# Sixteen-head attention in two layers of a decoder: tiled scores and mixes, one straight program instead of a loop over four groups

**Trace summary.** How to read it: one execution, slowest core, us unless ns; L and a number is a source line. 1 busy time by engine, 2 the same in 40 slices (tenths; PEclk the granted TensorE clock), 3 DMA queues, 4 the chain that set the end, 5 groups by cost and what they waited for, 6 DMA issues and landing times. The chain is left out here.

```text
span 4680.1 us, 87071 instructions
## 1 busy us (share of the span) xinstructions
PE 3747.2 (80%) x35812; PEld 2426.2 (52%) x35812; DVE 2746.6 (59%) x5604; ACT 1750.3 (37%) x2978; POOL 853.1 (18%) x789
## 2 busy tenths in 40 slices
PE   7876887786988877579888788788888487978887
PEld 4543445454455444346656656556556354545555
DVE  6776755677244555531566566656556466766754
ACT  4433333343223333222343434334334244444432
POOL 2210000000024343200121111112112032322310
PEclk9986888897988886689899899899898699999988
DMA  1000000001010000100100000000000200000000
GB/s 56 0 31 11 0 12 0 28 4 45 0 55 0 0 27 0 63 0 0 42 2 3 2 3 2 2 3 2 2 3 2 102 1 0 0 0 0 0 0 18
DMA packets 15528, 61.33 MB, mean 13 GB/s; under 512 B 544, under 2 KB 11296, under 8 KB 13600
## 3 DMA queue, kind: packets, MB, share of 16 engines
q1 hardware_dynamic: 15264, 57.37, 3.2%
HBM read 55.27 MB, written 2.10 MB: 12 GB/s over the span
## 5 line engine op out<-in xcount | busy, mean ns | idle before, releaser
L2766 PE MATMUL bank<-l_xnT,weights_odd 128*128 128x512 f32 x512 | 247.9, 632 | 15.8 <-ACT l_qk_heads L2890 8.4
L1531 POOL TENSOR_TENSOR l_q_rotated<-l_q_rotated,l_q_rotation_part 128x512 f32<-128x512 f32 x32 | 40.0, 1272 | 1159.3 <-DVE l_q_rotation_part L1494 1158.7
L2851 POOL TENSOR_TENSOR l_halves_swapped<-l_halves_swapped,constants 128x512 f32<-128x512 f32 x128 | 147.7, 1154 | 388.8 <-ACT l_halves_swapped L2883 388.8
L354 POOL TENSOR_TENSOR l_att_probs<-l_att_probs,l_att_max 128x512 f32<-128x512 f32 x128 | 133.2, 1041 | 399.7 <-DVE l_att_max L326 399.7
L281 PEld LDWEIGHTS bank<-constants,l_att_probs 128*128 128x128 f32 x832 | 96.4, 144 | 180.3 <-ACT l_att_probs L380 85.2
L281 PE MATMUL bank<-constants,l_att_probs 128*128 128x128 f32 x832 | 136.4, 288 | 61.6 <-DVE l_att_probs L312 38.9
L380 ACT ACTIVATE l_att_probs<-l_att_probs 128x512 f32<-128x512 f32 x208 | 131.4, 632 | 145.1 <-POOL l_att_probs L354 108.4
L2538 ACT COPY l_off_diag_y_then_z<-bank 128x512 f32<-128x512 f32 x80 | 46.9, 586 | 365.9 <-PE bank L2271 300.4
L370 ACT COPY l_att_probsT<-bank 128x512 f32<-128x512 f32 x208 | 120.8, 581 | 150.5 <-PE bank L281 149.9
L2766 PEld LDWEIGHTS bank<-l_xnT,weights_odd 128*128 128x128 f32 x512 | 100.1, 203 | 137.5 <-issue 105.3
L2439 DVE TENSOR_TENSOR l_invT_blocks<-l_invT_blocks,bank 128x512 f32<-128x512 f32 x64 | 44.0, 688 | 215.8 <-PE bank L2282 215.8
(11 more groups left out here) (474 smaller groups left out, 9497.9 us busy)
## 6 DMA issues: line engine op xcount, KB each, us to landing
weights_odd<-in_weights_dram SPq DMA_DIRECT2D x1, 7314.0 KB, 20.4
weights_odd<-in_weights_dram SPq DMA_DIRECT2D x1, 7248.5 KB, 19.8
weights_even<-in_weights_dram SPq DMA_DIRECT2D x1, 4618.0 KB, 13.8
weights_even<-in_weights_dram SPq DMA_DIRECT2D x1, 4608.0 KB, 13.6
weights_odd<-in_ctx_dram SPq DMA_DIRECT2D x2, 2048.0 KB, 11.9
weights_even<-in_weights_dram SPq DMA_DIRECT2D x1, 3468.0 KB, 10.8
weights_even<-in_weights_dram SPq DMA_DIRECT2D x1, 3072.0 KB, 10.3
weights_odd<-in_weights_dram SPq DMA_DIRECT2D x1, 2132.0 KB, 8.6
```

Source lines behind the costliest of these rows:

```text
L354: pool.tensor_tensor(v, v, self.mx[:, u % R, :].unsqueeze(2).broadcast_to([P, 4, P]), ALU.subtract).then_inc(s.shifted, 1)
L2766: last = pe.matmul(out, a, b, start=(k == 0), stop=(k == KC - 1))
L2851: pool.tensor_tensor(by_seq(sw[:, n % 2, :]), by_seq(sw[:, n % 2, :]), table("rope128_sin"), ALU.mult).then_inc(s.rot_sin, 1)
```

**Old kernel.**

| | before |
|---|---|
| time, median of 3 runs | 4688.72 us (4684.4 to 4695.53) |
| the profiled execution's own time | 4682.29 us |
| its span | 4680.1 us |
| TensorE matmul busy (PE) | 3747.2 us, 80% |
| TensorE weight load busy (PEld) | 2426.2 us, 52% |
| VectorE busy (DVE) | 2746.6 us, 59% |
| ScalarE busy (ACT) | 1750.3 us, 37% |
| GpSimd busy (POOL) | 853.1 us, 18% |
| granted TensorE clock, mean | 0.876 of full speed |

**Computes.**

```python
# sublayer 0: q, k, v = split of norm(x) @ w_qkv
q = q / sqrt(16)
scores = jnp.einsum('bqhd,bkhd->bhqk', q, k)
scores = jnp.where(causal_mask[None, None], scores, NEG)
attn = jax.nn.softmax(scores, axis=-1)
out = jnp.einsum('bhqk,bkhd->bqhd', attn, v).reshape(b, s, HIDDEN)
return out @ w_out
# sublayer 4: Q from norm(x), K and V from a context of 128 positions per sequence, each with a bias; no mask
scores = jnp.einsum('bhsd,bhtd->bhst', Q, K) * scale
attn = jax.nn.softmax(scores, axis=-1)
ctx = jnp.einsum('bhst,bhtd->bhsd', attn, V).transpose(0, 2, 1, 3).reshape(B, S, D_MODEL)
return ctx @ Wo.T + bo
```

**Change tried.** Both layers become one straight program over 64 units. The preparation of group g+1 is cut into 8 steps, each through the one bank 5, and put between the units of group g; q, k, v and the context are double-buffered. The score matmuls contract 32 rows (two heads, the other zeroed in one of 2 copies of k instead of 8) in row tiles of TensorE; two row tiles with two banks make two units. v is padded to 32 columns per head, and a pair of units is mixed by matmuls of 32 output rows, in column tiles, so that the result is already transposed; matmuls with a matrix of ones in the same form replace VectorE's sums. VectorE takes the reciprocal of a 128x128 block and multiplies once per pair. The transposes of the output and their copies go; the columns of v and the rows of the output weights are permuted on the host. The transposed probabilities have one bank (4) instead of two.

```diff
+    parity, ones_half, ident = C["parity16"], C.split("ones_half", 2), C["ident"]
+    RING, UNITS, PREP, SLOTS = 4, 4 * B, 8, (0, 2, 3, 4, 6, 8, 10, 12)
+    LAST = UNITS + 8 + 2
...
+            return stack.enter_context(core.sbuf(name, shape, F32))
+        xnT, qT, kT = sb("xnT", [P, KC, GT]), sb("qT", [P, 2, KC, GT]), sb("kT_by_parity", [P, 2, KC, 2, GT])
+        v = sb("v_padded", [P, 2, GB, 2, 8, 32])
+        sm, pT, mx = sb("probs", [P, RING, BANK]), sb("probsT", [P, 4, BANK]), sb("max", [P, RING, 4])
+        rsum, oT = sb("sums_inverse_t", [P, 2, P]), sb("oT", [P, 2, D])
...
+            ctxT = sb("ctxT", [P, 2, KC, GT])
+            bk_by = sb("bk_by_parity", [P, KC, 2])
+        T, stage = core.bank[4], core.bank[5]
...
+        def prepared_at(t):
+            return (t // 16 + 1, SLOTS.index(t % 16)) if t % 16 in SLOTS and 0 <= t < UNITS - 16 else (0, None)
+        with nc.Block(no_gpsimd_drain=True) as block:
             @block.tensor
             def _(pe):
...
+                def prepare(g, i):
+                    n, e = PREP * g + i, g % 2
+                    source = ctxT[:, e] if cross else xnT
+                    if n:
...
+                    if i < 2:
+                        for j in range(GB):
...
+                            last = pe.transpose(stage[:, j * P:(j + 1) * P], norm.xn[:, j, i * P:(i + 1) * P], ident)
+                    elif i < 6:
+                        w, src, c = (wq, xnT, i - 2) if i < 4 else (wk, source, i - 4)
+                        if cross and i == 4:
...
                         for k in range(KC):
...
+                            last = pe.matmul(stage[:, :], w[:, k, c * P:(c + 1) * P], src[:, k, :], start=(k == 0),
+                                             stop=(k == KC - 1))
+                    else:
+                        for j in (2 * (i - 6), 2 * (i - 6) + 1):
+                            for k in range(KC):
+                                last = pe.matmul(stage[:, (j % 2) * D:(j % 2 + 1) * D], source[:, k, j * P:(j + 1) * P],
+                                                 wv[:, k, :], start=(k == 0), stop=(k == KC - 1))
+                    last.then_inc(s.staged, 1)
+                def scores(pair):
+                    g, j = pair // 8, pair // 2 % 4
+                    rows, e = (2 * (pair % 2), 2 * (pair % 2) + 1), g % 2
+                    if pair % 8 == 0:
+                        pe.wait_ge(s.staged_taken, PREP * (g + 1))
+                    if pair >= 2:
+                        pe.wait_ge(s.masked, 2 * pair - 2)
+                    for c in range(KC):
+                        for r in rows:
+                            p = slice(32 * r, 32 * r + 32)
+                            last = pe.matmul(core.bank[r][:, c * D:(c + 1) * D].rearrange("p (e k) -> p e k", e=2),
+                                             qT[p, e, c, j * P:(j + 1) * P], kT[p, e, c, :, j * P:(j + 1) * P], start=True,
+                                             stop=True, tile_position=(32 * r, 0))
+                            if c == KC - 1:
+                                last.then_inc(s.scores_ready, 1)
+                def turn(u):
+                    pe.wait_ge(s.exped, u + 1)
+                    if u:
+                        pe.wait_ge(s.probsT_ready, u)
                     for i in range(4):
...
+                        last = pe.transpose(T[:, i * P:(i + 1) * P], sm[:, u % RING, i * P:(i + 1) * P], ident)
+                    last.then_inc(s.probs_turned, 1)
+                def mix(m):
+                    g, j, b = m // 8, m // 2 % 4, m % 2
+                    to = core.bank[6 + b]
+                    pe.wait_ge(s.probsT_ready, 2 * m + 2)
+                    if m >= 2:
+                        pe.wait_ge(s.oT_ready, m - 1)
+                    if b and m >= 3:
+                        pe.wait_ge(s.x_added, (m - 1) // 2)
+                    for part in range(2):
+                        for half in range(2):
+                            for q in range(4):
+                                w = ones_half[:, half, :] if part else v[:, g % 2, j, half, 4 * (q // 2) + 2 * b + q % 2, :]
+                                last = pe.matmul(to[32 * q:32 * q + 32, part * P:(part + 1) * P], w,
+                                                 pT[:, (2 * m + half) % 4, q * P:(q + 1) * P], start=(half == 0),
+                                                 stop=(half == 1), tile_position=(0, 32 * q))
+                    last.then_inc(s.mixed, 1)
+                def project(n):
+                    pe.wait_ge(s.oT_ready, 2 * n + 2)
+                    for b in range(2):
+                        last = pe.matmul(core.bank[7][:, D:2 * D], oT[:, n % 2, b * P:(b + 1) * P], wout[:, b, :],
+                                         start=(b == 0), stop=(b == 1))
+                    last.then_inc(s.out_ready, 1)
+                for i in range(PREP):
+                    prepare(0, i)
+                scores(0), scores(1)
+                for t in range(LAST + 1):
+                    if t % 2 == 0 and 2 <= t < UNITS - 2:
+                        scores(t // 2 + 1)
+                    if 0 <= t - 2 < UNITS:
+                        turn(t - 2)
+                    g, i = prepared_at(t)
+                    if g:
+                        prepare(g, i)
+                    if t % 2 == 0 and 0 <= t - 4 < UNITS:
+                        mix((t - 4) // 2)
+                    if t >= 9 and t % 4 == 1 and (t - 9) // 4 < B:
+                        project((t - 9) // 4)
             @block.vector
             def _(dve):
...
+                def unit(u):
+                    k, r = u % RING, u % 4
+                    b = core.bank[r]
+                    dve.wait_ge(s.scores_ready, u + 1)
+                    if u >= RING:
+                        dve.wait_ge(s.probs_turned, u - RING + 1)
+                    if cross:
+                        dve.tensor_reduce(mx[:, k, :], heads(b[:, :]), AX_X, ALU.max).then_inc(s.max_ready, 1)
+                        dve.wait_ge(s.max_ready, u + 1)
+                        dve.tensor_tensor(heads(sm[:, k, :]), heads(b[:, :]),
+                                          mx[:, k, :].unsqueeze(2).broadcast_to([P, 4, P]), ALU.subtract).then_inc(
+                            s.masked, 1)
+                    else:
+                        dve.tensor_tensor(heads(sm[:, k, :]), heads(b[:, :]),
+                                          C["causal"].unsqueeze(1).broadcast_to([P, 4, P]), ALU.add).then_inc(s.masked, 1)
+                        dve.wait_ge(s.masked, u + 1)
+                        dve.tensor_reduce(mx[:, k, :], heads(sm[:, k, :]), AX_X, ALU.max).then_inc(s.max_ready, 1)
+                def finish(m):
+                    n, b = m // 2, m % 2
+                    dve.wait_ge(s.mixed, m + 1)
+                    dve.reciprocal(rsum[:, b, :], core.bank[6 + b][:, P:2 * P]).then_inc(s.sums_inverse, 1)
+                    dve.wait_ge(s.sums_inverse, m + 1)
+                    if n >= 2:
+                        dve.wait_ge(s.out_ready, n - 1)
+                    dve.tensor_tensor(oT[:, n % 2, b * P:(b + 1) * P], core.bank[6 + b][:, 0:P], rsum[:, b, :],
+                                      ALU.mult).then_inc(s.oT_ready, 1)
                 if cross:
...
+                norm.stats_nth(dve, 0, 1)
+                dve.wait_ge(s.staged, 2)
+                norm.rows_nth(dve, 0, 1)
...
+                for t in range(LAST + 3):
+                    if t < UNITS:
+                        unit(t)
+                    if t >= 5 and t % 2 == 1 and (t - 5) // 2 < 2 * B:
+                        finish((t - 5) // 2)
+                    if t >= 10 and t % 4 == 2 and (t - 10) // 4 < B:
+                        add((t - 10) // 4)
+                    g, i = prepared_at(t - 2)
...
+                    if g and i == 2:
+                        norm.stats_nth(dve, g, (g + 1) % GROUPS)
+                    if g and i == 3:
+                        norm.rows_nth(dve, g, (g + 1) % GROUPS)
             @block.gpsimd
             def _(pool):
...
+                pool.memset(v[:, :, :, :, :, :], 0.0).then_inc(s.v_zero, 1)
+                if not cross:
+                    for u in range(UNITS):
+                        k = u % RING
+                        pool.wait_ge(s.max_ready, u + 1)
+                        pool.tensor_tensor(heads(sm[:, k, :]), heads(sm[:, k, :]),
+                                           mx[:, k, :].unsqueeze(2).broadcast_to([P, 4, P]), ALU.subtract).then_inc(
+                            s.shifted, 1)
             @block.scalar
             def _(act):
...
+                def prepare(g, i):
+                    n, e = PREP * g + i, g % 2
...
+                    act.wait_ge(s.staged, n + 1)
+                    if i < 2:
+                        act.copy(xnT[:, i, :], stage[:, :]).then_inc(s.staged_taken, 1)
+                    elif i < 4:
...
```

(86 more changed lines are left out.)

131 lines of the change are left out of this document (68 added, 63 removed).

**After the run.** Faster: a run takes 1.5% less time than it did.

| | after |
|---|---|
| time, median of 4 runs | 4618.53 us (4610.15 to 4622.93); before, now 4 runs: 4688.55 us |
| ratio | 0.9847, 95% interval 0.9828 to 0.9866: 70.0 us faster |
| the profiled execution's own time | 4620.55 us |
| its span | 4618.8 us, 61.3 us less than before |
| granted TensorE clock, mean | 0.868 (before 0.876) |

The traced execution of the kernel before (4682.29 us) was shorter than all four timed ones, so the two traces differ by 61.3 us and the medians by 70.0.

What follows compares the result with a forecast made beforehand. TensorE was taken to bound both layers: 58 us less per layer plus a little from barriers, minus perhaps 20 for the ends and something for switching, left about 35 each, some 70 of 4688.72: 4615 us, range 4540 to 4690.

Steps and rivals of the forecast that it cites:

- TensorE bounds both layers: Layers 0 and 4: units follow each other with little idle time on TensorE; passes 66.4 and 70.1 us apart.
- the change takes 14.5 us from it per group: TensorE, each pass of layers 0 and 4: scores and mixes together lose about 8.5 + 6 us, 58 us per layer.
- The distances of passes: First copies of k in a pass, said to start 66.4 us apart in layer 0 and 70.1 in layer 4.
- the tiles overlap: Scores and mixes: tiles at once give 8.5 us instead of 17.0, and some 10 instead of 15.9, per pass.
- price for no overlap: Mixes: 256 records at 0.16 us make 41 us per pass instead of 15.9, about 25 us more in eight passes.
- slower ending near 4820 us: Mixes without overlapping tiles: 200 us more, the 70 us gained counted off; slower by over 0.2% had chance 0.15.
- a little more: Preparation in both layers: idle time around its matmuls, run-in and run-out paid once instead of four times; no size given.
- The ends: Both layers: first preparation through a single bank and the last drain cost perhaps 20 us per layer.
- switching between tile shapes: Units of both layers: switching several times per unit costs something; no size given.
- 35 each: Layers 0 and 4: about 35 us left as gain in each, some 70 of 4688.72.
- nothing else moves: Sublayers outside 0 and 4: the forecast gives them no term; its some 70 us come from the two layers alone.

**Why the prediction was right, and why by luck in part.**

The kernel went from 4688.55 to 4618.53 us, where 4615 was forecast. The main cause is that TensorE, which bounds both attention layers, has less to do. In a group of 16 units (4 sequences) it is busy for 43.6 us instead of 57.5 in sublayer 0 and for 44.7 instead of 57.6 in sublayer 4, some 107 us over the eight groups. Its idle time in a group fell as well, from 7.4 to 4.1 and from 10.8 to 5.4 us, some 35 us in all. So groups follow each other in 47.7 and 50.1 us instead of 64.9 and 68.4. The ends of the layers cost 39 us of this, which leaves the two layers 102.9 us shorter; sublayers that the change doesn't touch then lost a third of it.

Three runs took one part of the change back, all else as changed. With the four column tiles of the mixes used in turn, groups of sublayer 0 took 54.8 us and 53.2 of the 102.9 us came back (a single run). With VectorE's sums put back beside TensorE's, 22.5 came back. With the eight preparation steps of a group in one lump, 79.2 came back and the kernel took as long as before (4705.84 us beside 4700.48). These overlap and do not add up. The lump is also not the old preparation: it goes through one bank, where the kernel before had one for each of six projections. TensorE and ScalarE take turns at that bank for 20 us, VectorE has no work for 19.3 of them, and in sublayer 0 a group then takes 66.2 us, longer than before the change. So spreading is what makes a single bank affordable; how much it gained over the old preparation no run shows, except that TensorE's whole idle time was 7.4 and 10.8 us per pass there.

The steps of the forecast, one by one:

- That TensorE bounds both layers, and that the change takes 14.5 us from it per group, was right: it took 13.9 and 12.9. The scores went from 17.0 to 9.1 us (8.5 forecast), mixes with sums from 15.9 to 10.7 (10 forecast). The distances of passes that the forecast names, 66.4 and 70.1 us, are misread by 1.5 and 1.7 us, since they run from a first copy of k to a last one; no term of its sum rests on them.
- That the tiles overlap was right. The mixes and sums of a pair of units take 1.08 us, and 2.46 with the tiles in turn. The forecast's price for no overlap, 0.16 us per record taken from transposes, was twice what it is (2.46/32 = 0.08 us), so its slower ending near 4820 us was too dark: with the mixes in turn the kernel took 4674.43 us.
- That the removed barriers and run-ins gain "a little more" is the term that was mis-sized: it had no number in the sum. TensorE's idle time per group fell by 3.3 and 5.4 us, 35 us over the eight groups.
- The ends, forecast at 20 us per layer, cost 25.4 and 13.8: right in the mean and in neither layer. The forecast also allowed a few us for switching between tile shapes, a cost that no run here shows by itself. In all the layers gained 43.3 and 59.6 us where 35 each was forecast, 33 us more.
- That nothing else moves was the second error, and it hid the first. By the median times other sublayers took 33 us, by the two traces 41 (30.4 in sublayer 9, 10.0 in the attention of sublayer 11, 1 net elsewhere). A forecast with the right gain of 103 and without this loss would have said some 4586. That the two errors cancel to 4 us is luck.

The loss in sublayer 11 comes from where VectorE's instructions lie. The change makes the program ahead of that sublayer's loop 436 VectorE instructions longer, by a count of the two programs. Behind each of the loop's three branches back to its start, VectorE's first instruction then starts 2.7 us late with nothing in the trace to wait for. With 69 idle memsets and their block added far ahead, 512 longer in all, the delay was gone and the sublayer took 766.4 us instead of 777.1; so it did with 69 reductions in place of the memsets. A block of matmuls on TensorE in the same place, with the same barrier, left it at 777.1, so the barrier is not what helps. With VectorE's sums put back, 128 instructions more than the change alone, the sublayer took 776.8 us. The Trainium skill's page "Runtime: NRT & Kernel Launch", section "Instruction fetch mechanics", says that instructions are fetched in blocks of 256 and that a taken branch to a place that isn't held makes the engine wait for a fetch. The delay right behind the loop's branch, and its end when the shift was 512, a multiple of 256, agree with that; no run here shows the fetch itself.

The loss in sublayer 9 goes with where TensorE's instructions lie, not with when the sublayer starts. In the six kernels with TensorE's program where the change puts it (two of them five instructions further), it took 1436 to 1450 us; in the two without the change and the two in which 116 more matmuls moved it, 1406 to 1423. With the old start time and the new place it took 1437.2 us, with a start 53 us early and the moved place 1422.6. Waits of TensorE that nothing in the trace releases separate the same two sets: 105 to 121 us in the six (109.5 with the change alone), 95 to 98 in the four. So 12 of the 30.4 us are such waits. The rest, some 19, goes with the clock (0.91 to 0.89), which those waits may lower; that they do is argued, not shown, and two executions of the same instructions, with the same waits, lay 14 us apart. The traces overstate the loss: if all other sublayers take what their traces show, the median times leave 22 us of loss for the change, 13 to 31 for the five of the six kernels that were timed more than once, and -4 to 4 for those with the old or the moved place. That is an estimate from the differences of the medians and of the traces.

**What to carry to other kernels.**

When an engine bounds a stage, price its busy time per group and its waits per group as two terms, and give both a number: here the first was forecast within 2 us per group, and the second, left without a number, was 35 us of the gain. A preparation that goes through one buffer has to be spread between the units: in one lump it cost 79 us here, with the engines taking turns at the buffer. When a view gives the first and the last start of several copies, measure from the first copy of one group to the first of the next. Compare two traces stage by stage and not by their spans, since a total that fits can be two errors that cancel. When an untouched loop changes its time after an edit elsewhere, look for "issue" waits on its first instructions, and shift the program before looking for another cause.

**What the runs showed of the hardware.**

- The place of a program's instructions cost or gave 10 us in one loop (2.7 us behind each of three branches back) in a program of 4620 us. In another loop it went with 7 to 23 us more of waits that nothing in the trace releases.
- Four column tiles of 128x32, with 128 float32 columns to move, ran 2.3 times as fast side by side as in turn (1.08 and 2.46 us for 32 records). The Trainium skill's page "TensorEngine Tiling (Array Packing)", section "Theoretical Speedup", gives up to 4 times for a dimension of 32; the measured factor, which compares with the same tiles in turn, is well short of that.
- VectorE's reciprocal of a 128x128 float32 block in PSUM took 0.96 us, while a multiplication that reads the same kind of block took 0.29 us.
